# First loads in another order with a semaphore each, and context of the first attention in four buffers

### Which function is being tuned?

```python
x = x + L0_xattn(layernorm(x), ctx, ctx, ...)   # causal, 16 heads of 16, only the first 32 context rows count
x = x + L0_attn(layernorm(x), bv_q, bv_k, bv_v) # q, k, v are x times sign(bv); sigmoid instead of softmax
x = x + L0_ffn(layernorm(x), ...)               # shared GEGLU and top 2 of 12 experts
x = x + L1_xattn(layernorm(x), ctx, ...)        # argmax row of ctx per token, then attention
x = x + L1_attn(layernorm(x), ...)              # rotary, causal
x = x + L1_ffn(layernorm(x), ...)               # top 2 of 8 experts, then a projection

def L0_xattn(q, k, v, Wq, bq, Wk, bk, Wv, bv, Wo, bo):
    qh, kh, vh = heads(q @ Wq + bq), heads(k @ Wk + bk), heads(v @ Wv + bv)
    logits = where(causal, qh @ kh.T / sqrt(16), -inf)
    return (softmax(logits) @ vh) @ Wo + bo
```

### Which lines change?

The first loads are issued in another order, and each group has its own semaphore: `ident` (identity, row mask and key bias), `Wk0`, `qv` (Wq0, Wv0), `cst` (the other constants and the bias rows), `late` (Wo0 and the signs' vectors). x comes in tiles 0, 1 to 3 and 4 to 15 instead of four times four. The context has four buffers; tiles 0 to 2 are among the first loads, and in step st tile st + 3 is loaded. ScalarE takes the signs at the start of attention 1 instead of at the very start, and VectorE's preparations are split in three (the causal mask one step later, the sign masks at attention 1). Three semaphores that nobody waits on are gone.

```diff
+FIRST_CST = WHERE["row_mask"][1]
-        CT = sb("CT", [P, 2, C2, P])
+        CT = sb("CT", [P, 4, C2, P])
...
+        X_LOADS = ((0, 1), (1, 4), (4, 16))
+        s_first = {n: new_sem("s_first_" + n) for n in ("ident", "Wk0", "qv", "cst", "late")}
...
         def _(sp):
-            sp.dma_start(X[:, 0:4, :], a["x"][:, 0:4, :]).then_inc(s_x[0], 16)
-            sp.dma_start(cst[:], a["cst"]).then_inc(s_load[0], 16)
-            for n in wname[:4]:
-                sp.dma_start(W[n], a[n]).then_inc(s_load[0], 16)
-            sp.dma_start(qk_bias[:], a["qk_bias"]).then_inc(s_load[0], 16)
-            sp.dma_start(rows0[:], a["rows0"].to_broadcast([P, 2, D])).then_inc(s_load[0], 16)
-            sp.dma_start(sign_cols[:], a["sign_cols"]).then_inc(s_load[0], 16)
-            sp.dma_start(sign_v[:], a["sign_v"].to_broadcast([P, D])).then_inc(s_load[0], 16)
-            for q in range(1, 4):
-                sp.dma_start(X[:, 4 * q:4 * q + 4, :], a["x"][:, 4 * q:4 * q + 4, :]).then_inc(s_x[q], 16)
+            def load_ctx(t):
+                sp.dma_start(CT[:, t % 4, :, :], a["ctx32"][:, t:t + 1, :, :]).then_inc(s["ctx"][t % 2], 16)
+            def load_w(n):
+                sp.dma_start(W[n], a[n]).then_inc(s_first[{"Wk0": "Wk0", "Wo0": "late"}.get(n, "qv")], 16)
+
+            load_x(0, 1)
+            sp.dma_start(cst[:, 0:FIRST_CST], a["cst"][:, 0:FIRST_CST]).then_inc(s_first["ident"], 16)
+            load_ctx(0)
+            load_w("Wk0")
+            sp.dma_start(qk_bias[:], a["qk_bias"]).then_inc(s_first["ident"], 16)
+            load_w("Wq0")
+            load_w("Wv0")
+            load_x(1, 4)
+            load_ctx(1)
+            sp.dma_start(rows0[:], a["rows0"].to_broadcast([P, 2, D])).then_inc(s_first["cst"], 16)
+            sp.dma_start(cst[:, FIRST_CST:], a["cst"][:, FIRST_CST:]).then_inc(s_first["cst"], 16)
+            load_ctx(2)
+            load_w("Wo0")
+            sp.dma_start(sign_cols[:], a["sign_cols"]).then_inc(s_first["late"], 16)
+            sp.dma_start(sign_v[:], a["sign_v"].to_broadcast([P, D])).then_inc(s_first["late"], 16)
+            load_x(4, 16)
...
-                if k == 0 and live(tf):
+                if k == 0 and tf >= 1 and live(tf + 2):
                     wait(sp, "v_ps", 0, tf - 1)
-                    sp.dma_start(CT[:, tf % 2, :, :], a["ctx32"][:, one(tf), :, :]).then_inc(s["ctx"][tf % 2], 16)
+                    load_ctx(tf + 2)
...
         def _(act):
-            act.wait_ge(s_load[0], 16 * 9)
...
-            nc.scalar.activation(sign_cols[:], sign_cols[:], ACT.Sign).then_inc(s_sign, 1)
-            nc.scalar.activation(sign_v[:], sign_v[:], ACT.Sign).then_inc(s_sign, 1)
+            def take_signs():
+                act.wait_ge(s_first["late"], 48)
+                nc.scalar.activation(sign_cols[:], sign_cols[:], ACT.Sign).then_inc(s_sign, 1)
+                nc.scalar.activation(sign_v[:], sign_v[:], ACT.Sign).then_inc(s_sign, 1)
...
+                if k == 1 and st == -1:
+                    take_signs()
...
         def _(pe):
-            pe.wait_ge(s_load[0], 16 * 9)
+            pe.wait_ge(s_first["ident"], 32)
...
                 def project_key():
+                        if ta == 0:
+                            pe.wait_ge(s_first["Wk0"], 16)
```

More of the change, by code:

```diff
@@ L82 @@
     "ctx": (0,), "bias": (0,), "k_ps": (0, 2), "k_sb": (0,), "q_ps": (0, 2), "q_sb": (0, 2),
-    "qk_ps": (3,), "rope": (3,), "rot": (3,), "qt_ps": (3,), "qt_sb": (3,),
+    "qk_ps": (3,), "rope": (3,), "rot": (3,), "qt_ps": (3,),
     "v_ps": (0, 3), "v_sb": ATTN, "vb": ATTN, "kb": ATTN, "kb1": (0, 1), "sc_ps": ATTN, "mx": (0, 2, 3), "sub": (0, 2, 3),
@@ L266, in wait_dma @@
             need(eng, s[name][t % 2], dma_count(name, k, t))
-        s_load = [new_sem(f"s_load{i}") for i in range(4)]
+        s_load = [None] + [new_sem(f"s_load{i}") for i in range(1, 4)]
         s_prep = new_sem("s_prep")
@@ L273, in build @@
         s_route_step = new_sem("s_route_step")
-        s_x = [new_sem(f"s_x{i}") for i in range(4)]
+        X_LOADS = ((0, 1), (1, 4), (4, 16))
+        s_x = [new_sem(f"s_x{i}") for i in range(len(X_LOADS))]
+        s_first = {n: new_sem("s_first_" + n) for n in ("ident", "Wk0", "qv", "cst", "late")}
         PAIRED = ["xs", "w1", "w2", "b2", "y_out", "gy"]
@@ L280, in build @@
                 "y_out", "gy", "mix"]
-        ms = [{n: [new_sem(f"m{m}_{n}{i}") for i in range(2)] if n in PAIRED else new_sem(f"m{m}_{n}") for n in MSEM}
+        UNUSED = ((0, "shift"), (0, "u"))
+        ms = [{n: [new_sem(f"m{m}_{n}{i}") for i in range(2)] if n in PAIRED else new_sem(f"m{m}_{n}") for n in MSEM if (m, n) not in UNUSED}
               for m in range(2)]
@@ L369, in _, with load_x @@
         def _(sp):
-            sp.dma_start(X[:, 0:4, :], a["x"][:, 0:4, :]).then_inc(s_x[0], 16)
-            sp.dma_start(cst[:], a["cst"]).then_inc(s_load[0], 16)
-            for n in wname[:4]:
-                sp.dma_start(W[n], a[n]).then_inc(s_load[0], 16)
-            sp.dma_start(qk_bias[:], a["qk_bias"]).then_inc(s_load[0], 16)
-            sp.dma_start(rows0[:], a["rows0"].to_broadcast([P, 2, D])).then_inc(s_load[0], 16)
-            sp.dma_start(sign_cols[:], a["sign_cols"]).then_inc(s_load[0], 16)
-            sp.dma_start(sign_v[:], a["sign_v"].to_broadcast([P, D])).then_inc(s_load[0], 16)
-            for q in range(1, 4):
-                sp.dma_start(X[:, 4 * q:4 * q + 4, :], a["x"][:, 4 * q:4 * q + 4, :]).then_inc(s_x[q], 16)
+            def load_x(t0, t1):
+                sp.dma_start(X[:, t0:t1, :], a["x"][:, t0:t1, :]).then_inc(s_x[X_LOADS.index((t0, t1))], 16)
+            def load_ctx(t):
[18 more added lines that the diff above has]
+            load_x(4, 16)
             def ahead(v):
@@ L527, in attention_step @@
                 if k == 1 and live(ta):
+                    if ta == 0:
+                        pool.wait_ge(s_sign, 2)
                     wait(pool, "xn", 1, ta + 1)
@@ L541, in attention_step @@
                 if k == 0 and st == 0:
-                    pool.wait_ge(s_load[0], 16 * 9)
-                    pool.wait_ge(s_sign, 2)
+                    pool.wait_ge(s_first["cst"], 32)
                 if k == 0 and live(ta):
@@ L651, in attention_step @@
                 if k == 0 and st == 0:
+                    act.wait_ge(s_first["ident"], 32)
+                    act.wait_ge(s_prep, 2)
+                if k == 1 and st == -1:
+                    take_signs()
+                if k == 1 and st == 0:
                     act.wait_ge(s_prep, 6)
@@ L728, in move_rotated_q @@
                         wait(act, "qt_ps", 3, tb + 1)
-                        move(QK[:, tb % 2, 0:2, :], two(bank[2][:, 0:2 * P])).then_inc(s["qt_sb"], 1)
+                        move(QK[:, tb % 2, 0:2, :], two(bank[2][:, 0:2 * P]))
                 def spread_rotated_k(heads):
@@ L894, in prepare, with prepare_mask, prepare_signs @@
             def prepare():
-                dve.wait_ge(s_load[0], 16 * 9)
+                dve.wait_ge(s_first["ident"], 32)
+                nc.vector.tensor_scalar(k_bias[:], const("row_mask"), qk_bias[:, 2:3], None, ALU.mult).then_inc(s_prep, 1)
                 nc.vector.tensor_copy(ident_bf[:], const("ident")).then_inc(s_prep, 1)
+            def prepare_mask():
+                dve.wait_ge(s_first["cst"], 32)
                 nc.vector.tensor_copy(causal_bf[:], const("causal")).then_inc(s_prep, 1)
+            def prepare_signs():
                 dve.wait_ge(s_sign, 2)
                 nc.vector.tensor_tensor(sign_qk[:], sign_cols[:, 0, :], sign_cols[:, 1, :], ALU.mult).then_inc(s_prep, 1)
-                dve.wait_ge(s_prep, 4)
+                dve.wait_ge(s_prep, 5)
                 nc.vector.tensor_tensor(sign_mask[:], const("row_mask").unsqueeze(1).to_broadcast([P, C2, HG]),
                                         sign_qk[:].unsqueeze(2).to_broadcast([P, C2, HG]), ALU.mult).then_inc(s_prep, 1)
-                nc.vector.tensor_scalar(k_bias[:], const("row_mask"), qk_bias[:, 2:3], None, ALU.mult).then_inc(s_prep, 1)
                 dve.wait_ge(s_prep, 6)
@@ L938, in attention_step @@
                     prepare()
+                if k == 0 and st == 1:
+                    prepare_mask()
+                if k == 1 and st == 0:
+                    prepare_signs()
                 def softmax_less_max():
@@ L954, in normalise_stats @@
                         if k == 0:
-                            for q in ([0] if tf < 4 else range(4)):
-                                dve.wait_ge(s_x[q], 16)
+                            dve.wait_ge(s_x[next(q for q, (t0, t1) in enumerate(X_LOADS) if t0 <= tf < t1)], 16)
                         elif k == 2:
@@ L1455, in attention_step @@
                 if k == 0 and st == 1:
-                    pe.wait_ge(s_prep, 6)
+                    pe.wait_ge(s_prep, 4)
                 def score():
@@ L1517, in project_out @@
                     if k != 1 and live(to):
```

(14 more changed lines are left out.)

### What does the profiler show before the change?

The page is one execution under the profiler, slowest core; times in us unless marked ns, Lnnn a source line. Parts: engine busy times, 40 slices in busy tenths (PEclk is TensorE's granted clock), DMA queues, the critical chain, the costliest instruction groups (busy, mean ns, idle before and its releaser), DMA issues.

```text
span 1307.5 us, 31315 instructions
## 1 busy us (share of the span) xinstructions
PE 1135.0 (87%) x10904; PEld 948.1 (73%) x10904; DVE 567.1 (43%) x1808; ACT 471.7 (36%) x1322; POOL 244.2 (19%) x297
## 2 busy tenths in 40 slices
PE   3899677899999999999994788789983799999966
PEld 3687455455899999999993566557652699999943
DVE  3586544454222222222223577457876132232233
ACT  3565544111222222222221345457661243444411
POOL 2111322072000000000002444123447000000044
PEclk9999756899999999999996799999995799999977
DMA  5522222124444115532243566211223545234233
GB/s 171 153 65 63 75 53 57 38 99 136 138 154 162 48 48 202 184 100 69 80 154 137 161 197 197 54 33 43 51 66 126 177 126 163 71 118 147 89 93 116
DMA packets 112799, 144.20 MB, mean 110 GB/s; under 512 B 49712, under 2 KB 98480, under 8 KB 107824
## 3 DMA queue, kind: packets, MB, share of 16 engines
q1 hardware_dynamic: 101744, 119.17, 30.0%
q0 software_dynamic: 6912, 18.88, 4.4%
q10 hardware_dynamic: 4032, 4.75, 1.1%
HBM read 109.19 MB, written 33.56 MB: 109 GB/s over the span
## 4 chain that ended last, share of the span: by engine, by line
PE 68%; DMA 12%; DVE 7%; issue 5%; POOL 3%; SPq 3%; ACT 2%; DVEq 0%; POOLq 0%
PE ps L1721 13%; PE pq L1721 7%; PE pk L1721 7%; PE po L1730 6%; PE pp L1730 6%; DMA GY<-expert_rows,packed 6%; PE pq L1446 4%; DMA W<-in_W 3%; PE po L1582 3%; PE ps L1476 2%; PE py L1446 2%; PE px L1432 2%; PE pp L1513 2%; PE px L1446 2%; POOL GY L587 2%
## 5 line engine op out<-in xcount | busy, mean ns | idle before, releaser
L1353 DVE SCALAR_TENSOR_TENSOR HB<-ps,W,GS 128x128 f32<-128x128 f32 x424 | 129.3, 347 | 291.3 <-PE ps L1721 291.3
L1721 PE MATMUL ps<-XT,W 128*128 128x128 f32 x1696 | 224.9, 276 | 0.0
L1721 PEld LDWEIGHTS ps<-XT,W 128*128 128x128 f32 x1696 | 207.3, 193 | 0.0
L587 POOL DMA_INDIRECT GY<-expert_rows,packed x64 | 61.6, 962 | 654.5 <-DMA expert_rows<-YS 633.1
L631 ACT COPY XT<-px 128x256 f32<-128x256 f32 x148 | 55.0, 372 | 278.8 <-PE px L1432 276.2
L1721 PE MATMUL pq<-XT,W 128*128 128x128 f32 x848 | 113.5, 277 | 4.0 <-DMA W<-in_W 4.0
L1721 PE MATMUL pk<-XT,W 128*128 128x128 f32 x848 | 112.8, 276 | 1.3 <-DMA W<-in_W 1.3
L1721 PEld LDWEIGHTS pq<-XT,W 128*128 128x128 f32 x848 | 104.0, 193 | 5.6 <-issue 3.9
L846 ACT ACTIVATE GS<-pk,W 128x128 f32<-128x128 f32 x212 | 66.2, 363 | 112.6 <-PE pk L1721 112.6
L1721 PEld LDWEIGHTS pk<-XT,W 128*128 128x128 f32 x848 | 104.0, 193 | 1.6 <-DMA W<-in_W 1.6
L846 ACT ACTIVATE GS<-pq,W 128x128 f32<-128x128 f32 x212 | 66.2, 363 | 93.2 <-PE pq L1721 93.2
(11 more groups left out here) (217 smaller groups left out, 1782.6 us busy)
## 6 DMA issues: line engine op xcount, KB each, us to landing
W<-in_W SPq DMA_DIRECT2D x12, 1542.0 KB, 7.0
CXT<-in_ctxT SPq DMA_DIRECT2D x16, 1028.0 KB
XS<-sorted_rows SPq DMA_DIRECT2D x84, 128.0 KB, 2.0
b<-in_b SPq DMA_DIRECT2D x84, 128.0 KB, 3.0
expert_rows<-YS SPq DMA_DIRECT2D x84, 128.0 KB, 2.7
W<-in_W SPq DMA_DIRECT2D x9, 1028.0 KB, 5.6
W<-in_W SPq DMA_DIRECT2D x12, 768.0 KB, 6.0
v_rows<-VS SPq DMA_DIRECT2D x48, 136.0 KB
```

The source lines that it names most:

```text
L587: nc.gpsimd.indirect_dma_start(out=GY[:, t % 2, c, :], out_offset=None, in_=expert_rows[m], in_offset=bass.IndirectOffsetOnAxis(ap=packed[ ...
L1353: last = nc.vector.scalar_tensor_tensor(out=HB[:, u, 2 * r + i, :], in0=bank[3 + par][:, i * P:(i + 1) * P], scalar=bias, in1=GS[:, par, i ...
L1721: last = mm(bank[bk][:, i * P:(i + 1) * P], W1[:, u, col:col + P], XT[:, u, c, :], start=(c == 0), stop=(c == 1))
```

### How long did it take before?

| | before |
|---|---|
| median of 3 runs (lowest to highest) | 1310.16 us (1306.42 to 1325.39) |
| the profiled execution's own time | 1309.27 us |
| its span in the profile | 1307.5 us |
| TensorE busy | 1135.0 us (87%) |
| VectorE, ScalarE, GpSimd busy | 43%, 36%, 19% |
| mean granted TensorE clock | 0.915 of full speed |
| DMA moved | 144.20 MB, 110 GB/s on average |
| chain that ended last | PE 68%, DMA 12%, DVE 7%, issue 5%, POOL 3%, SP's queue 3% |

### What did the forecast say?

Loads, not TensorE, were taken to bound the kernel where the change acts. Gains of 8.5, 3.7 and 5.1 us less 6 us of costs made 11.3 us, giving 1298 us, range 1286 to 1309.

### Did it help?

Run time went down by 1.2%.

| | before | after |
|---|---|---|
| median (lowest to highest) | 1309.82 us (1306.42 to 1325.39), 4 runs | 1292.69 us (1288.37 to 1300.81), 4 runs |
| ratio, 95% interval | | 0.9882 [0.984, 0.9923] |
| the profiled execution's own time | 1309.27 us | 1288.37 us |
| its span | 1307.5 us | 1286.5 us |
| its mean granted TensorE clock | 0.915 | 0.922 |

The change makes the kernel 1.2% faster, which at the median is 1309.82 x 0.0118 = 15.5 us, clear of the noise and short of 2%; by the interval anything from 10 to 21 us fits, and the medians themselves lie 17.1 us apart. The two profiled executions lie 21 us apart; the 5.5 us beyond the ratio's 15.5 are no more than executions of one kernel differ by (the four of after spread over 12 us). Of these 5.5, attention 1 holds 3.3: it took 109.1 us instead of 112.4, at a granted clock of 0.70 instead of 0.66.

A forecast was written before the change was run, and what follows sets the result against it.

The forecast's parts named there:

- First key projection at 6 to 7 us: Start of attention 0: needing only 0.59 MB of loads, TensorE's first key projection comes at 6 to 7 us, ten earlier.
- First values at about 12.5 us: Start of attention 0: first values need the remaining constants, 2.4 MB in at 255 GB/s; 8.5 us of gain kept.
- the 4.3 MB: First loads through the last 1.57 MB of x: all landed near 20 us, with the first values' store queued behind.
- The wait of 3.7 us for the context of tile 2 goes: Attention 0, first later context wait: four buffers hold context three steps ahead, gaining 3.7 us.
- the late store of the first values costs 3 us: Attention 0: store and rereading of first values queue behind the last x load, taking back about 3 us.
- The wait of 5.1 us in the burst goes: Attention 0, second later context wait: removed by context held three steps ahead in four buffers, gaining 5.1 us.
- late values take back 2 us: Burst at 40 to 64 us: reread values also arrive late, taking back about 2 us.
- The signs at the start of attention 1 cost 1 us of ScalarE: Seam to attention 1: signs taken where the next attention starts may cost ScalarE about 1 us.
- The gain reaches the end: After the first attention: the same work follows, merely earlier, so the summed 11.3 us should reach the kernel's end.
- The feared lower clock after an earlier start: Later in the kernel: an earlier start meets a lower granted clock, part of the strongest contrary case, 1316 us.

### Why was the prediction right, and which terms were off?

The measured cause is that loads no longer hold TensorE in the first attention: its first key projection starts at 5.80 us instead of 16.88, the two later waits for context are gone, and its last tile starts at 102.05 us instead of 117.34, 15.3 us earlier. The whole kernel gained 15.5 us (0.9882, interval 0.984 to 0.9923). The forecast was 1298 us (1286 to 1309) by the same mechanism, a sum of 11.3 us; the measured median is 1292.69 us. The mechanism was right, and the sum was too small. Term by term:

- First key projection at 6 to 7 us, ten earlier: it came at 5.80 us, 11.1 earlier. Its price was the moment at which the first 0.52 MB of x had landed before, 5.5 us, for 0.59 MB in another order.
- First values at about 12.5 us, so that tile 1 keeps 8.5 us of the head start: the values were taken at 12.38 us, released by the rest of the constants, and tile 1 started 8.0 us earlier. The figure came true, but not by the sum given for it: 2.4 MB at 255 GB/s are 9.4 us. In the same way the 4.3 MB (4.5 by the sizes of the loads) that were to land near 20 us are 17 us at that rate; both forecasts hold about 3 us for which no row was named.
- The wait of 3.7 us for the context of tile 2 goes, and the late store of the first values costs 3 us: the store was issued at 12.84 us and its rereading at 19.37, and TensorE waited 1.48 us for it. Tile 3 started 10.3 us earlier where the terms up to there made 8.5 + 3.7 - 3 = 9.2.
- The wait of 5.1 us in the burst goes, and late values take back 2 us: this is the term that was mis-sized most, 5.0 us net instead of 3.1. The late values did cost what was said (steps of 8.51 and 6.22 us where 6.07 is the pace, 2.6 us in sum). But the burst had cost 12.13 + 7.59 - 2 x 6.07 = 7.6 us before, not the 5.1 of the wait alone; 1.5 of the rest lay in the step behind it, at a lower clock of TensorE.
- The signs at the start of attention 1 cost 1 us of ScalarE: no cost shows. They ran at 108.38 us, ScalarE then stood idle for 2.01 us until the softmax had its input (2.42 us at this place in the kernel before), and they brought no table load of their own (ACT's page row has 1321 instructions instead of 1322, one table load fewer at the start).
- The gain reaches the end: attention 1 took its first statistics at 107.5 us instead of 122.8, the same 15.3 us earlier, and the total gained 15.5. That the two agree so closely is luck: the interval of the total is 10 to 21 us, and attention 1 alone took 107.0 to 117.1 us in five traces with the same work in it, shorter the higher its granted clock (0.73 to 0.62). The feared lower clock after an earlier start did not come: the mean of the profiled executions is 0.922 instead of 0.915.

The clock shows in the stretches of the kernel before, behind the two later waits and around them:

```profile
29.70:33.30 3.60, 3.56 (x17) 3.56 (x18) 0.69 (x1) 1.58 (x4) 0.00 (x0) 0.54 0.32 67
36.60:49.00 12.40, 12.38 (x199) 10.09 (x197) 10.03 (x25) 7.97 (x22) 2.49 (x4) 1.00 0.44 111
49.00:61.10 12.10, 6.68 (x100) 5.03 (x98) 6.81 (x18) 4.58 (x13) 2.48 (x4) 0.98 0.78 253
61.10:65.50 4.40, 4.35 (x22) 4.12 (x23) 0.87 (x3) 1.58 (x4) 0.00 (x0) 0.66 0.27 62
```

After TensorE had stood for 3.74 and 5.11 us the granted clock (the third number from the end, ahead of DMA share and GB/s) was 0.54 and 0.66, mostly the lower level of 1.2 GHz, and the step behind the second wait took 7.59 us instead of 6.07. In the changed kernel every stretch from 19.3 to 100 us has 1.00, those with its waits of 1.5 and 1.7 us too:

```profile
19.30:26.30 7.00, 5.43 (x95) 4.31 (x94) 4.62 (x12) 3.66 (x10) 1.24 (x2) 1.00 0.50 139
...
38.70:47.20 8.50, 6.41 (x100) 5.02 (x99) 4.98 (x13) 3.93 (x11) 1.25 (x2) 1.00 0.93 303
```

With the new order alone, two context waits of 5.04 and 5.07 us remained, and the 3.6 us behind each had 0.50. The Trainium skill, "TensorE: Matmul & The Clock Gate", section "HAM oscillation — how this bites in real kernels", describes this: a long wait for DMA between matmuls drops the clock, and the next work starts at the lower rate. The traces agree behind these four waits, with 0.50 to 0.66.

Neither part of the change carries the gain alone; the start times show it more sharply than the totals, whose intervals lie close together. With the new order of loads alone the kernel took 1302.45 us (0.9962 [0.9927, 0.9996]) and the last tile started 5.1 us earlier: the context of tile 2 was held back behind the store and rereading of the first values, and TensorE waited 5.04 us for it. With the four buffers alone it took 1301.12 us (0.9942 [0.9906, 0.9979]), 8.7 us earlier. The wait in the burst came from the zeroing of spare rows: with that moved out of the first attention, the step that had taken 12.13 us took 6.08 with two buffers as before. The total of that one run (1309.56 us) did not improve: the zeroing fell into attention 1 instead, where TensorE stood for 5.04 us behind it.

### What carries over to other kernels?

An early start is only worth what the next loads let it keep: here a head start of 11 us was down to 6.1 us by tile 3 as long as the next context tile was issued behind a store that the issuing engine waits for, and stayed at 10.3 us with three tiles loaded ahead. A stall of TensorE should be priced by the steps around it against the steady step, not by the row of the wait: 7.6 us here for a wait of 5.1 us. And a transfer that nobody needs soon belongs behind the needed ones in the same queue, since on a queue of its own it raised the wait for the weights from 0.8 to 5.0 us (one run). A burst that is moved and not hidden is paid elsewhere: the zeroing cost TensorE a wait of 5.1 us in the first attention and one of 5.0 us in the next.

### What did the runs show of the hardware?

- The profile's granted clock reads 1.00 at the very start, while the matmuls there are slow: the first eight key matmuls of the changed kernel took 1.92 us at 5.80 us, and again 1.92 us at 13.97 us, where 1.06 us is the pace from 19.34 us on. With the new order alone, where the query projection between them had not waited 0.78 us for its weights, the eight at 13.47 us took 1.06 us. The durations say more of the first microseconds than the clock's column.
- Moving the last 1.57 MB of x to ScalarE's queue raised the query projection's wait for weights from 0.8 to 5.0 us in one run. The Trainium skill, "DMA: Bandwidth & Descriptors", section "Issuing engines are not separate DMA queues", says that transfers of all issuing engines share the same 16 DMA engines and interleave; this run agrees.
- Issuing slows down under load: the four rereads of values took 1.75 us of the sync engine when the DMA was quiet, and in the kernel before 3.93 us at 51.17 us, in the burst; with the burst moved into attention 1, 3.96 us at 149.72 us. What stands behind them in program order, the next context load among it, is late by that too.
- ScalarE's Sign ran between other functions at the start of attention 1 without a table load in the timeline; the two took 0.21 and 0.41 us.
